# Bias rows by a transfer, distance products in pairs, low parts in another order: a graph network kernel on eight cores

## The chip, the cores and the metric

The kernel runs on the 8 cores of one Trainium2 chip. Each core works on two of the 16 graphs of the batch with its own copy of the weights; the cores exchange nothing. The metric is the device time of one execution in microseconds, taken on the slowest core. A profile shows one execution on the slowest core; the engines in it are PE (TensorE's products; PEld is its load of the stationary operand), DVE (VectorE), ACT (ScalarE), POOL (GpSimd) and SP (SyncE, which here only issues transfers).

## What is computed

For each graph there are 512 nodes with 128 features, `x`, and a symmetric adjacency matrix with ones on the diagonal. Two residual layers follow each other, each with a layer norm behind it:

```python
# layer 0
h = relu(bn1(conv1(x)));  x_conv = relu(bn2(conv2(h)) + x)        # conv1 of width 1, conv2 of width 17 over the nodes
s = x @ w_se.T + b_se                                             # 3 columns
dist = |s_n|^2 + |s_m|^2 - 2 s_n.s_m
A = exp(-dist) * adj;  x_nmp = A @ relu(x @ w_msg.T + b_msg)
r, z, n = GRU gates of [x_conv, x_nmp] and x
x = layernorm(x + (1 - z) * n + z * x)
# layer 1
zz = x @ W.T + bW;  e = leaky(ai_n + aj_m) where adj > 0          # graph attention with one head
x = layernorm(x + softmax(e) @ zz)
```

## The kernel before, in words

Everything of layer 0 is kept transposed, features on the 128 partitions and the 512 nodes along the row (N = 512). The nodes of one axis are cut into C = 4 chunks of 128 where they have to stand on the partitions. The two graphs g = 0 and 1 run through the same stages one behind the other, with the stages of the one woven into those of the other. There are no loops around this: each engine has one list of calls, written out by hand (VectorE's from line 1092, ScalarE's from 680, GpSimd's from 436, TensorE's from 1553, SyncE's from 265). Each call waits for the semaphores that it names and then issues its instructions, so the order on an engine is the order of its list, and an instruction that waits holds back all that stand behind it in that list.

**Accuracy.** Many products use the type fp32r: one with 512 columns takes 0.23 us of the chain (line 1222), one in plain fp32 0.86 (1356). To keep the accuracy an operand v is split into a high part (v rounded to fp32r, a copy by ScalarE) and a low part (v minus the high part, by VectorE or GpSimd), and a product becomes three: high times high, high times low, low times high (lines 1216 to 1218, 1222, 1223 and 1226). `wh` and `wl` are the parts of the weights, in the ranges "near", "far", "sums" and "hh"; `xh`, `xl` those of x; `hh`, `hl` those of the convolution's input; `AT_high`, `AT_low` those of the masked kernel matrix.

**The start.** SyncE issues the loads: x of graph 0, `first` (the weights of conv1, of the messages and of s), three transfers of conv2's taps, x of graph 1, the adjacency matrices and the later weights. ScalarE issues `cols` (all per-feature columns) and `row`, the biases that lie along a row: b_msg, b_se, bW and two scalars, 262 numbers in one partition. TensorE starts with products of zeros (line 1463), then conv1(0) (1482), then `rows_everywhere` (1473), which multiplies a column of ones by `row` and so puts the biases on all partitions of a PSUM bank; ScalarE copies that to `rows` (641) behind h_out(0) (493). Then come the message products (1493), whose results VectorE adds the bias to (`messages`, 814), and conv2.

**conv2.** Its 17 taps are worked off on even and odd nodes apart with differences and sums of taps, so that half of the products are shared by both. For graph 0 `conv2_shared_plain` takes sums of taps (made by VectorE's `sum_taps`, 1089, four calls) in plain fp32 (1512), with some plain even taps between them (1275), and, ahead of the last part, `uv_turn(0)` (1257). The later taps and all of graph 1 use the three products on split operands.

**Distances.** `distance_terms` (834 to 839, VectorE) and `distance_squares` (349 to 361, GpSimd, six instructions in a chain) build `uv` from the s part of the messages; TensorE turns it (1257), ScalarE copies it to U and V (594, 515), and one plain product per chunk gives minus the distances in the banks B_A and B_B in turn (1269). ScalarE's exponential goes to E (522), which has two chunk buffers, so that the exponential of chunk i waits for the mask of chunk i - 2. `mask_AT` (995) multiplies E by the adjacency to AT, and `aggregate(0)` (1356) multiplies the messages by AT. Graph 1 does this with split operands: `masked_high` (627), `masked_low` (850) and `aggregate_three` (1366, 1367 and 1369: for each chunk high times high, low times high, high times low).

**Behind that.** The gates (rz_hidden, rz_messages, conv_rz, n_sum, conv_n) need conv_sum, its ReLU xc (529) and the aggregate xn (536) with their low parts. Then the norm: y is turned, VectorE takes its statistics (923, 931), GpSimd raises the variance to the power -0.5 (`norm_scale`, 371, written to rstd), and VectorE makes z_att (`z_columns`, 951) and z (`z_rows`, 1057). TensorE spreads z_att over the partitions (1416), ScalarE applies the leaky ReLU (650), VectorE's `mask_scores` (1080) masks the scores and takes their row maximum, ScalarE's `exp_scores` (585) the exponential and its sum, TensorE turns the result (1438) and multiplies it by z (1451). At the end come the statistics of the second norm (972, 977), GpSimd's power (431), the outputs (ScalarE 677 for graph 0, VectorE 1041 for graph 1) and the stores: graph 0 in one piece on ScalarE's queue (631), graph 1 in two halves on SyncE's (282).

Of the kernel before, what the change touches and what calls it, by code (L numbers as in the profile page):

```python
# [20 lines left out]
ALU = mybir.AluOpType  # L21
ACT = mybir.ActivationFunctionType
# [4 lines left out]
def resnorm_kernel(nc, xT_dram, adj_dram, adjT_dram, w_dram, cols_dram, rows_dram, out_dram, TAPS, SE):  # L27
    G, D, N = xT_dram.shape
    P = 128
# [27 lines left out]
    with ctx:  # L57
# [42 lines left out]
        gru_half = sb("gru_half", [P, 3])  # L100
        row, ones = sb("row", [1, AUG + D + 2]), sb("ones", [1, P])
        rows = sb("rows", [P, AUG + D + 2])
# [24 lines left out]
        U, V = sb("U", [P, N], F32R), sb("V", [P, N], F32R)  # L127
        E, AT = sb("E", [P, 2, N]), sb("AT", [P, C, N])
        conv_sum = sb("conv_sum", [P, N])
# [76 lines left out]
        first_loaded, W_loaded = sem("first_loaded"), sem("W_loaded")  # L206
        cols_loaded, row_loaded = sem("cols_loaded"), sem("row_loaded")
        ones_set, rows_mm, rows_ready = sem("ones_set"), sem("rows_mm"), sem("rows_ready")
        x_loaded = [sem(f"x_loaded{g}") for g in range(G)]
# [45 lines left out]
        @block.sync  # L255
        def _(sp):
            w_at = FIRST - 1
            taps = w_dram[:, w_at:w_at + (EVEN + ODD) * D].rearrange("p (k o) -> p k o", o=D)
            hidden = w_dram[:, w_at + (EVEN + ODD) * D:w_at + (EVEN + ODD + 3) * D].rearrange("p (k o) -> p k o", o=D)
            gates = w_dram[:, w_at + (EVEN + ODD + 3) * D:w_at + (EVEN + ODD + 9) * D].rearrange("p (k o) -> p k o", o=D)  # L260

            def rows_of(adjacency, g):
                return adjacency[g].rearrange("(c p) m -> p c m", p=P)

            sp.dma_start(xT[:, 0, :], xT_dram[0]).then_inc(x_loaded[0], 16)
            sp.dma_start(first[:, 0:FIRST - 1], w_dram[:, 0:FIRST - 1]).then_inc(first_loaded, 16)
            sp.dma_start(raw_w[:, 0:NEAR, :], taps[:, 0:NEAR, :]).then_inc(taps_loaded[0], 16)
            sp.dma_start(raw_w[:, NEAR:FAR, :], taps[:, NEAR:FAR, :]).then_inc(taps_loaded[1], 16)
            sp.dma_start(raw_w[:, FAR:HH, :], taps[:, FAR:HH, :]).then_inc(taps_loaded[2], 16)
            sp.dma_start(xT[:, 1, :], xT_dram[1]).then_inc(x_loaded[1], 16)  # L270
            sp.dma_start(adjT[:, 0], rows_of(adjT_dram, 0)).then_inc(adjT_loaded[0], 16)
            sp.dma_start(raw_w[:, HH:TAP_SUM, :], hidden).then_inc(hidden_loaded, 16)
            sp.dma_start(gate_w[:], gates).then_inc(gates_loaded, 16)
            sp.dma_start(raw_W[:], w_dram[:, w_at + (EVEN + ODD + 9) * D:]).then_inc(W_loaded, 16)
            sp.dma_start(adj_in[:, 0], rows_of(adj_dram, 0)).then_inc(adj_loaded[0], 16)
            sp.dma_start(adjT[:, 1], rows_of(adjT_dram, 1)).then_inc(adjT_loaded[1], 16)
            sp.dma_start(adj_in[:, 1], rows_of(adj_dram, 1)).then_inc(adj_loaded[1], 16)

            out_rows = out_dram[G - 1].rearrange("(c p) d -> p c d", p=P)
            for first_chunk, end in ((0, C // 2), (C // 2, C)):  # L280
                sp.wait_ge(s[f"out_done{G - 1}"], end)
                sp.dma_start(out_rows[:, first_chunk:end, :], out_sb[:, G - 1, first_chunk:end, :]).then_inc(out_stored, 16)
            sp.wait_ge(out_stored, 16 * 3)


        @block.gpsimd
        def _(pool):
# [96 lines left out]
            def mask_AT(g, c):  # L384
                pool.wait_ge(s["E_done"], C * g + c + 1)
                pool.wait_ge(adjT_loaded[g], 16)
                if g:
                    pool.wait_ge(s["nmp_mm"], g)
                pool.tensor_tensor(AT[:, c, :], E[:, c % 2, :], adjT[:, g, c, :], ALU.mult).then_inc(s[f"AT_done{c}"], 1)

# [48 lines left out]
            distance_squares(0)  # L439
            weights_low("sums")  # L440
            fold_gate_biases()
# [22 lines left out]
        def _(act):  # L464
# [52 lines left out]
            def exp_dist(g, c):  # L517
                i = C * g + c
                act.wait_ge(s["dist_mm"], i + 1)
                if i >= 2:  # L520
                    act.wait_ge(s[f"AT_done{(i - 2) % C}"], (i - 2) // C + 1)
                act.activation(E[:, c % 2, :], (B_A, B_B)[c % 2][:], ACT.Exp).then_inc(s["E_done"], 1)  # L522

# [104 lines left out]

            def store(g):
                act.wait_ge(s[f"out_done{g}"], C)  # L630
                act.dma_start(out_dram[g].rearrange("(c p) d -> p c d", p=P), out_sb[:, g]).then_inc(out_stored, 16)

            def setup():

                act.dma_start(cols[:], cols_dram).then_inc(cols_loaded, 16)
                act.dma_start(row[:], rows_dram).then_inc(row_loaded, 16)

            def rows_out():

                act.wait_ge(rows_mm, 1)  # L640
                act.activation(rows[:], B_C[:, 0:AUG + D + 2], ACT.Copy).then_inc(rows_ready, 1)

# [39 lines left out]
            h_out(0)  # L682
            rows_out()
            weights_high("near")
            h_difference_high(0)
            shift_x(0)
            weights_high("far")
            message_relu(0)
            V_out(0)
            U_out(0)  # L690
            weights_high("sums")
            x_high(1)
# [34 lines left out]
            exp_scores(0, 1)  # L727
            exp_scores(0, 2)
            conv_relu(1)
            exp_scores(0, 3)  # L730
            aggregate_out(1)
# [29 lines left out]
            output(0, 3)  # L761
            store(0)


        @block.vector
        def _(dve):
            def setup():
                dve.memset(blank[:], 0.0).then_inc(blank_set, 1)  # L768
                dve.memset(ones[:], 1.0).then_inc(ones_set, 1)
                dve.memset(first[:, FIRST - 1:FIRST], 0.0).then_inc(pad_zeroed, 1)  # L770
# [17 lines left out]
            def fold_att_const():  # L788
                dve.wait_ge(rows_ready, 1)
                dve.wait_ge(att_const_mm, 1)  # L790
# [16 lines left out]
            def messages(g, k):  # L807

                dve.wait_ge(s["msg_mm"], 2 * g + k + 1)
                dve.wait_ge(rows_ready, 1)  # L810
                if g:
# [178 lines left out]
            def mask_AT(g, c):  # L990
                dve.wait_ge(s["E_done"], C * g + c + 1)
                dve.wait_ge(adjT_loaded[g], 16)
                if g:
                    dve.wait_ge(s["nmp_mm"], g)
                dve.tensor_tensor(AT[:, c, :], E[:, c % 2, :], adjT[:, g, c, :], ALU.mult).then_inc(s[f"AT_done{c}"], 1)  # L995

# [53 lines left out]
            def z_rows(k):  # L1050
# [3 lines left out]
                dve.wait_ge(s["z_mm"], k + 1)  # L1054
                dve.wait_ge(rows_ready, 1)
                for c in chunks(k):
# [35 lines left out]
            setup()  # L1092
            sum_taps(0)
            messages(0, 0)
            messages(0, 1)
            sum_taps(1)
            distance_terms(0)
            fold_att_const()
            x_low(0)
            sum_taps(2)  # L1100
            sum_taps(3)
            h_difference_low(0)
            weights_low("far")
            weights_low("near")
            messages(1, 0)
            shared_sum(0)
            mask_AT(0, 0)
            mask_AT(0, 1)
            centre_W()
            mask_AT(0, 2)  # L1110
# [29 lines left out]

            mask_AT(1, 3)
            z_columns(0)
            norm_shift(0)
            z_rows(0)
            masked_low(0)
            masked_low(1)
            mask_scores(0, 0)
            mask_scores(0, 1)
            mask_scores(0, 2)
            mask_scores(0, 3)  # L1150
            masked_low(2)
            conv_sum_up(1)
            masked_low(3)
            conv_low(1)
# [58 lines left out]
        def _(pe):  # L1213
# [254 lines left out]

            def rows_everywhere():

                pe.wait_ge(ones_set, 1)
                pe.wait_ge(row_loaded, 16)
                pe.matmul(B_C[:, 0:AUG + D + 2], ones[:], row[:], start=True, stop=True).then_inc(rows_mm, 1)

            def conv1(g):
                pe.wait_ge(first_loaded, 16)
                pe.wait_ge(x_loaded[g], 16)
                if g:  # L1480
                    pe.wait_ge(rows_ready, 1)
                pe.matmul(CONV1_BANK[g][:], first[:, 0:D], xT[:, g, :], start=True, stop=True).then_inc(s["conv1_mm"], 1)  # L1482
# [71 lines left out]
            conv1(0)  # L1554
            rows_everywhere()
            attention_bias()
            message(0, 0)
            message(0, 1)
            conv2_shared_plain(0)
            conv1(1)  # L1560
            distances(0, 0)
            distances(0, 1)
            message(1, 0)
            conv2_even(0, PLAIN_EVEN, EVEN)
            distances(0, 2)
            conv2_odd(0, 0, 2)
            message(1, 1)
            distances(0, 3)
            conv2_odd(0, 2, ODD)
# [11 lines left out]
            conv2_shared(1, 0, 6)  # L1581
            distances(1, 2)
            conv2_shared(1, 6, EVEN)
            distances(1, 3)
            conv2_even(1, 0, 3)
# [88 lines left out]
```

## Time and profile before

| | us |
|---|---|
| three runs | 75.6, 76.08, 82.31 |
| median of them | 76.08 |
| the profiled execution | 75.63 |
| its span, first to last instruction, slowest core | 73.8 |
| spans of the eight cores | 72.9 to 73.8 |
| busy: PE, DVE, ACT, POOL | 66.9, 54.9, 46.2, 23.8 |
| transfers | 7.24 MB |

The span is what the profile's views show, and the rest of the execution's time, 1.8 us, lies around it. A busy time is the sum of the engine's instructions on the slowest core; products overlap their neighbours, so a product's own duration is longer than its distance from the next one. One run, 82.31, lies far above the other two.

### The profile page before, as it was taken

The numbers are of one execution on the slowest core, as the hardware profiler recorded it, in microseconds if no ns is written. First come the engines' busy times: TensorE is split into PE (matmuls) and PEld (weight loads), VectorE is DVE, ScalarE is ACT, GpSimd is POOL, SyncE is SP. The second block draws the span as 40 slices with busy tenths as digits, with TensorE's granted clock in tenths as the row PEclk, the third lists the DMA queues.
The fourth block names the chain that finished last, engine by engine and source line by source line (L and its number), as shares of the span: only waits on it lengthen the run. The fifth ranks groups of instructions, "written<-read, shape, count | busy, mean of one in ns | idle before, by whom it ended". The sixth has DMA issues, their size and how long they took to land.

```text
span 73.8 us, 1437 instructions; the slowest of 8 cores (72.9 to 73.8 us)
## 1 busy us (share of the span) xinstructions
PE 66.9 (91%) x422; PEld 55.4 (75%) x422; DVE 54.9 (74%) x158; ACT 46.2 (63%) x90; POOL 23.8 (32%) x60
## 2 busy tenths in 40 slices
PE   3999999999999999999999999989999999999100
PEld 1343988869994487889999999579999898799000
DVE  5200899709999999959987799963299869999800
ACT  0634596399493690678667199696569299952700
POOL 5162871019998538000004200010000701218800
PEclk9999999999999999999999999999999999999985
DMA  0979999989999800000000000000000000000073
GB/s 0 254 129 229 292 311 327 276 198 371 346 295 246 310 23 0 0 4 0 0 0 9 0 4 0 0 0 0 0 0 9 0 0 4 0 0 0 0 206 78
DMA packets 4633, 7.24 MB, mean 98 GB/s; under 512 B 401, under 2 KB 1810, under 8 KB 4626
## 3 DMA queue, kind: packets, MB, share of 16 engines
q1 hardware_dynamic: 3952, 6.88, 31.7%
q10 hardware_dynamic: 674, 0.27, 1.5%
q8 instruction: 3, 0.05, 0.3%
q14 instruction: 4, 0.03, 0.1%
HBM read 6.63 MB, written 0.52 MB: 97 GB/s over the span
## 4 chain that ended last, share of the span: by engine, by line
PE 77%; DVE 14%; POOL 2%; issue 2%; DVEq 0%
PE bank L1451 10%; PE bank L1216 6%; PE bank L1217 6%; PE bank L1218 6%; PE bank L1512 5%; PE bank L1463 5%; PE bank L1356 5%; PE bank L1438 4%; PE bank L1226 4%; PE bank L1222 4%; PE bank L1223 4%; PE bank L1482 3%; DVE AT_low L850 3%; PE bank L1493 3%; PE bank L1269 3%; DVE attention_space L1080 2%
## 5 line engine op out<-in xcount | busy, mean ns | idle before, releaser
L1216 PE MATMUL bank<-hh,wh 128*128 128x256 f32 x39 | 11.2, 287 | 0.0
L1217 PE MATMUL bank<-hl,wh 128*128 128x256 f32 x39 | 11.0, 282 | 0.0
L1218 PE MATMUL bank<-hh,wl 128*128 128x256 f32 x39 | 11.0, 282 | 0.0
L371 POOL TENSOR_TENSOR rstd<-mv,half_power 128x2 f32<-128x2 f32 (+1 forms) x3 | 2.8, 927 | 18.4 <-DVE mv L931 18.4
L1451 PE MATMUL bank<-z,attention_space 128*128 128x128 f32 x64 | 8.3, 278 | 0.1
L1451 PEld LDWEIGHTS bank<-z,attention_space 128*128 128x128 f32 x64 | 7.6, 192 | 0.5 <-DVE attention_space L1037 0.3
L1217 PEld LDWEIGHTS bank<-hl,wh 128*128 128x128 f32 x39 | 7.4, 189 | 0.2
L1216 PEld LDWEIGHTS bank<-hh,wh 128*128 128x128 f32 x39 | 7.4, 190 | 0.0
L1218 PEld LDWEIGHTS bank<-hh,wl 128*128 128x128 f32 x39 | 7.4, 189 | 0.0
L995 DVE TENSOR_TENSOR AT<-E,adjT 128x512 f32<-128x512 f32 x8 | 7.1, 891 | 0.1
L522 ACT ACTIVATE E<-bank 128x512 f32<-128x512 f32 x8 | 4.6, 587 | 2.4 <-PE bank L1269 1.4
L585 ACT ACTIVATE attention_space<-attention_space,neg_max 128x513 f32<-128x513 f32 x8 | 5.7, 730 | 0.1
L1089 DVE TENSOR_TENSOR attention_space<-attention_space 128x256 f32<-128x256 f32 x4 | 1.9, 483 | 5.2 <-DMA attention_space<-weights_dram 5.2
L1080 DVE CUSTOM_DVE_ANT_0 attention_space<-attention_space,adj_in 128x512 f32<-128x512 f32 x8 | 5.1, 685 | 0.6 <-ACT attention_space L663 0.6
L375 POOL TENSOR_TENSOR wl<-attention_space,wh 128x1024 fp32r<-128x1024 f32 (+1 forms) x2 | 3.9, 1934 | 5.0 <-ACT wh L474 5.0
L650 ACT ACTIVATE attention_space<-bank,z_att 128x512 f32<-128x512 f32 x6 | 3.8, 690 | 1.7 <-PE bank L1416 1.7
L1463 PE MATMUL bank<-blank 128*128 128x512 bf16 x8 | 3.6, 631 | 1.2 <-DVE blank L768 1.2
L1438 PE MATMUL bank<-ident,attention_space 128*128 128x128 f32 x32 | 4.4, 277 | 0.0
L1512 PE MATMUL bank<-h,attention_space 128*128 128x256 f32 x16 | 4.4, 393 | 0.0
L474 ACT ACTIVATE wh<-attention_space 128x1024 fp32r<-128x1024 f32 (+2 forms) x4 | 3.8, 942 | 0.8 <-DMA attention_space<-weights_dram 0.8
L882 DVE SCALAR_TENSOR_TENSOR q<-tr,ghb 128x256 f32<-128x256 f32 (+1 forms) x3 | 1.5, 514 | 3.2 <-ACT tr L553 3.2
L1438 PEld LDWEIGHTS bank<-ident,attention_space 128*128 128x128 f32 x32 | 3.5, 141 | 0.4 <-ACT attention_space L585 0.4
(167 smaller groups left out, 184.0 us busy)
## 6 DMA issues: line engine op xcount, KB each, us to landing
adjT<-adjT_dram SPq DMA_DIRECT2D x2, 1024.0 KB, 13.6
adj_in<-adj_dram SPq DMA_DIRECT2D x2, 1024.0 KB, 15.5
attention_space<-weights_dram SPq DMA_DIRECT2D x1, 576.0 KB, 7.5
xT<-xT_dram SPq DMA_DIRECT2D x2, 256.0 KB, 5.6
attention_space<-weights_dram SPq DMA_DIRECT2D x2, 256.0 KB, 6.1
gate_w<-weights_dram SPq DMA_DIRECT2D x1, 384.0 KB, 10.8
out_dram<-out_sb ACTq DMA_DIRECT2D x1, 256.0 KB, 2.7
out_dram<-out_sb SPq DMA_DIRECT2D x2, 128.0 KB, 3.2
```

The costliest lines, as they stand in the source:

```text
L375: pool.tensor_tensor(wl[:, RANGE[name], :], raw_of(name), wh[:, RANGE[name], :].bitcast(F32), ALU.subtract).then_inc(split[name], 1)
L522: act.activation(E[:, c % 2, :], (B_A, B_B)[c % 2][:], ACT.Exp).then_inc(s["E_done"], 1)
L585: act.activation(scores[:, c, :], leaked[:, c, :], ACT.Exp, bias=neg_max[:, c:c + 1], scale=-1.0, accum_out=den[:, g, c:c + 1]).then_inc(s ...
L995: dve.tensor_tensor(AT[:, c, :], E[:, c % 2, :], adjT[:, g, c, :], ALU.mult).then_inc(s[f"AT_done{c}"], 1)
L1080: dve.tensor_tensor_reduce(out=leaked[:, c, 0:N], in0=leaked[:, c, 0:N], in1=no_edge[:, g, c, :], scale=-1.0, scalar=-SINK, op0=ALU.add, o ...
L1216: pe.matmul(out, w[0], r[0], start=start, stop=False)
L1217: pe.matmul(out, w[0], r[1], start=False, stop=False)
L1218: return pe.matmul(out, w[1], r[0], start=False, stop=stop)
L1438: last = pe.transpose(chunk(bank, m), scores[:, c, m * P:(m + 1) * P], ident[:])
L1451: last = pe.matmul(out_chunk(g, c), pT[:, c, m * P:(m + 1) * P], z[:, g, m, :], start=False, stop=m == C - 1, skip_group_check=True)
L1463: pe.matmul(bank[:], blank[:, 0:P], blank[:], start=True, stop=True)
L1512: last = pe.matmul(B_Z[:, 0:HALF], raw_sums[:, a, :], odd_h(a), start=a == 0, stop=a == ODD - 1)
```

## The change

The biases along a row come as 128 equal rows, made on the host, and one transfer puts them on all partitions; it is issued on ScalarE's queue at the place where ScalarE copied them before. The spreading product, the column of ones and the semaphores between them go. E has four chunk buffers in the place of two, and the distance products stand in pairs in TensorE's list. VectorE takes weights_low("sums") from GpSimd, ScalarE's weights_high("sums") stands before message_relu(0), x_low(0) and sum_taps(1) move, and so do masked_low(0), (2) and (3), exp_scores(0, 3) and message(1, 0). Graph 0 is stored in two halves, the first on SyncE's queue.

```diff
-        row, ones = sb("row", [1, AUG + D + 2]), sb("ones", [1, P])
-        E, AT = sb("E", [P, 2, N]), sb("AT", [P, C, N])
+        E, AT = sb("E", [P, C, N]), sb("AT", [P, C, N])
...
# SyncE, stores
-            out_rows = out_dram[G - 1].rearrange("(c p) d -> p c d", p=P)
-            for first_chunk, end in ((0, C // 2), (C // 2, C)):
-                sp.wait_ge(s[f"out_done{G - 1}"], end)
-                sp.dma_start(out_rows[:, first_chunk:end, :], out_sb[:, G - 1, first_chunk:end, :]).then_inc(out_stored, 16)
-            sp.wait_ge(out_stored, 16 * 3)
+            for g, first_chunk, end in ((0, 0, C // 2), (G - 1, 0, C // 2), (G - 1, C // 2, C)):
+                sp.wait_ge(s[f"out_done{g}"], end)
+                sp.dma_start(out_dram[g].rearrange("(c p) d -> p c d", p=P)[:, first_chunk:end, :],
+                             out_sb[:, g, first_chunk:end, :]).then_inc(out_stored, 16)
+            sp.wait_ge(out_stored, 16 * 4)
...
# GpSimd
             distance_squares(0)
-            weights_low("sums")
             fold_gate_biases()
...
# ScalarE
-                if i >= 2:
-                    act.wait_ge(s[f"AT_done{(i - 2) % C}"], (i - 2) // C + 1)
-                act.activation(E[:, c % 2, :], (B_A, B_B)[c % 2][:], ACT.Exp).then_inc(s["E_done"], 1)
+                if g:
+                    act.wait_ge(s[f"AT_done{c}"], g)
+                act.activation(E[:, c, :], (B_A, B_B)[c % 2][:], ACT.Exp).then_inc(s["E_done"], 1)
...
-                act.dma_start(row[:], rows_dram).then_inc(row_loaded, 16)
-            def rows_out():
-                act.wait_ge(rows_mm, 1)
-                act.activation(rows[:], B_C[:, 0:AUG + D + 2], ACT.Copy).then_inc(rows_ready, 1)
+            def load_rows():
+                act.dma_start(rows[:], rows_dram).then_inc(rows_loaded, 16)
...
             h_out(0)
-            rows_out()
+            load_rows()
             weights_high("near")
             h_difference_high(0)
             shift_x(0)
             weights_high("far")
+            weights_high("sums")
             message_relu(0)
             V_out(0)
             U_out(0)
-            weights_high("sums")
...
             exp_scores(0, 2)
+            exp_scores(0, 3)
             conv_relu(1)
-            exp_scores(0, 3)
...
-            store(0)
+            store(0, C // 2, C)
# VectorE; the waits for rows_ready become waits for rows_loaded
             sum_taps(0)
+            sum_taps(1)
             messages(0, 0)
             messages(0, 1)
-            sum_taps(1)
             distance_terms(0)
             fold_att_const()
-            x_low(0)
             sum_taps(2)
             sum_taps(3)
             h_difference_low(0)
             weights_low("far")
             weights_low("near")
+            weights_low("sums")
+            shared_sum(0)
             messages(1, 0)
-            shared_sum(0)
             mask_AT(0, 0)
             mask_AT(0, 1)
+            x_low(0)
             centre_W()
...
             mask_AT(1, 3)
+            masked_low(0)
             z_columns(0)
             norm_shift(0)
             z_rows(0)
-            masked_low(0)
             masked_low(1)
+            masked_low(2)
             mask_scores(0, 0)
             mask_scores(0, 1)
             mask_scores(0, 2)
             mask_scores(0, 3)
-            masked_low(2)
+            masked_low(3)
             conv_sum_up(1)
-            masked_low(3)
...
# TensorE
-                pe.matmul(B_C[:, 0:AUG + D + 2], ones[:], row[:], start=True, stop=True).then_inc(rows_mm, 1)
...
             conv1(0)
-            rows_everywhere()
             attention_bias()
             message(0, 0)
             message(0, 1)
             conv2_shared_plain(0)
             conv1(1)
+            message(1, 0)
             distances(0, 0)
             distances(0, 1)
-            message(1, 0)
             conv2_even(0, PLAIN_EVEN, EVEN)
             distances(0, 2)
+            distances(0, 3)
             conv2_odd(0, 0, 2)
             message(1, 1)
-            distances(0, 3)
             conv2_odd(0, 2, ODD)
...
             distances(1, 2)
+            distances(1, 3)
             conv2_shared(1, 6, EVEN)
-            distances(1, 3)
...
# host
-    rows = rows[None]
+    rows = np.broadcast_to(rows, (D, rows.size))
```

## Rows read from the trace of the kernel before

**Rows 1.** Busy time by stretch: PE, PEld, DVE, ACT, POOL; PEclk, DMA share, GB/s

```profile
9.00:10.00 1.00, 1.00 (x6) 0.87 (x5) 0.96 (x7) 1.00 (x3) 0.75 (x3) 1.00 0.99 332
```

**Rows 2.** Waits: in total, how often, longest

```profile
DVE msg_raw L814 <- PE bank L1493: 2.5, 1, 2.5
...
PEld bank L1369 <- DVE AT_low L850: 1.1, 2, 0.7
```

**Rows 3.** The chain that ended last, 7 to 24 us: start, length, piece

```profile
8.51 1.04 PE bank L1512 x4
...
13.55 0.44 PE bank L1257 x4
...
22.24 3.43 PE bank L1356 x8
```

**Rows 4.** Timeline of 6 to 11 us: start, duration, engine, line

```profile
6.41 0.78 PE L1473 MATMUL bank<-row,ones 1*128 1x262 f32 x2
6.52 0.78 ACT L493 ACTIVATE h<-bank,bn_shift,bn_scale 128x512 f32<-128x512 f32 x1 [2.03 <-PE bank L1482]
...
7.57 0.69 DVE L1089 TENSOR_TENSOR attention_space<-attention_space 128x256 f32<-128x256 f32 x1 [5.19 <-DMA attention_space<-weights_dram]
...
8.19 0.80 DVE L814 TENSOR_TENSOR msg_raw<-bank,rows 128x264 f32<-128x264 f32 x2
...
9.06 0.32 POOL L349 TENSOR_TENSOR s_sq<-msg_raw 128x12 f32<-128x12 f32 x1 [0.33 <-DVE msg_raw L814]
...
11.00 0.29 POOL L361 TENSOR_SCALAR uv<-uv 128x8 f32<-128x8 f32 x1
```

**Rows 5.** DMA issues: queue, count, size, median us from issue to landing

```profile
out_dram<-out_sb ACTq DMA_DIRECT2D x1, 256.0 KB, 2.7
out_dram<-out_sb SPq DMA_DIRECT2D x2, 128.0 KB, 3.2
...
first<-weights_dram SPq DMA_DIRECT2D x1, 129.5 KB, 3.0
raw_W<-weights_dram SPq DMA_DIRECT2D x1, 64.0 KB, 10.5
cols<-columns_dram ACTq DMA_DIRECT2D x1, 8.5 KB, 3.3
```

**Rows 6.** DMA queues, 0 to 4 us: ScalarE's (q10), packets, MB

```profile
q10 hardware_dynamic: 146, 0.01, 2.7%
```

**Rows 7.** Timeline of 16 to 23 us: GpSimd's conversion and VectorE's masks

```profile
16.25 2.41 POOL L375 TENSOR_TENSOR wl<-attention_space,wh 128x1024 fp32r<-128x1024 f32 x1 [4.96 <-ACT wh L474]
...
17.73 2.08 DVE L995 TENSOR_TENSOR AT<-E,adjT 128x512 f32<-128x512 f32 x2
...
22.14 1.16 DVE L995 TENSOR_TENSOR AT<-E,adjT 128x512 f32<-128x512 f32 x1
```

**Rows 8.** Timeline of 39 to 49 us: around rstd and the second aggregation

```profile
39.56 0.65 DVE L995 TENSOR_TENSOR AT<-E,adjT 128x512 f32<-128x512 f32 x1
39.73 1.39 POOL L371 TENSOR_TENSOR rstd<-mv,half_power 128x4 f32<-128x4 f32 x1 [10.48 <-DVE mv L931]
...
41.15 0.60 DVE L951 SCALAR_TENSOR_TENSOR z_att<-bank,rstd,att_const 128x2 f32<-128x2 f32 x4 [0.94 <-POOL rstd L371]
...
45.27 0.40 PE L1366 MATMUL bank<-AT_high,msg_high 128*128 128x512 f32 x1
...
48.42 0.50 PE L1369 MATMUL bank<-AT_low,msg_high 128*128 128x512 f32 x1 [0.29 <-DVE AT_low L850]
```

**Rows 9.** Timeline of 66 to 68 us: a power on GpSimd, VectorE beside it

```profile
66.78 1.04 POOL L431 TENSOR_TENSOR rstd<-mv,half_power 128x4 f32<-128x4 f32 x1
67.09 0.16 DVE L1064 SCALAR_TENSOR_TENSOR stats<-den 128x4 f32<-128x4 f32 x1
```

**Rows 10.** Timeline of 68 to 71 us: outputs and stores

```profile
68.14 1.50 ACT L677 ACTIVATE out_sb<-bank,shift,rstd 128x128 f32<-128x128 f32 x4 [1.00 <-POOL shift L427]
...
69.70 1.02 SPq L282 DMA_DIRECT2D out_dram<-out_sb  x2
```

More of the change, by code:

```diff
@@ L206, in resnorm_kernel @@
         first_loaded, W_loaded = sem("first_loaded"), sem("W_loaded")
-        cols_loaded, row_loaded = sem("cols_loaded"), sem("row_loaded")
-        ones_set, rows_mm, rows_ready = sem("ones_set"), sem("rows_mm"), sem("rows_ready")
+        cols_loaded, rows_loaded = sem("cols_loaded"), sem("rows_loaded")
         x_loaded = [sem(f"x_loaded{g}") for g in range(G)]
@@ L388, in mask_AT @@
                     pool.wait_ge(s["nmp_mm"], g)
-                pool.tensor_tensor(AT[:, c, :], E[:, c % 2, :], adjT[:, g, c, :], ALU.mult).then_inc(s[f"AT_done{c}"], 1)
+                pool.tensor_tensor(AT[:, c, :], E[:, c, :], adjT[:, g, c, :], ALU.mult).then_inc(s[f"AT_done{c}"], 1)
             def x_low(g):
@@ L627, in masked_high, with store @@
                 act.activation(AT_high[:, c, :], AT[:, c, :], ACT.Copy).then_inc(s[f"AT_high_done{c}"], 1)
-            def store(g):
-                act.wait_ge(s[f"out_done{g}"], C)
-                act.dma_start(out_dram[g].rearrange("(c p) d -> p c d", p=P), out_sb[:, g]).then_inc(out_stored, 16)
+            def store(g, first, end):
+                act.wait_ge(s[f"out_done{g}"], end)
+                act.dma_start(out_dram[g].rearrange("(c p) d -> p c d", p=P)[:, first:end, :],
+                              out_sb[:, g, first:end, :]).then_inc(out_stored, 16)
             def setup():
                 act.dma_start(cols[:], cols_dram).then_inc(cols_loaded, 16)
-                act.dma_start(row[:], rows_dram).then_inc(row_loaded, 16)
-            def rows_out():
-                act.wait_ge(rows_mm, 1)
-                act.activation(rows[:], B_C[:, 0:AUG + D + 2], ACT.Copy).then_inc(rows_ready, 1)
+            def load_rows():
+                act.dma_start(rows[:], rows_dram).then_inc(rows_loaded, 16)
             def leaky(g, c):
@@ L768, in setup @@
                 dve.memset(blank[:], 0.0).then_inc(blank_set, 1)
-                dve.memset(ones[:], 1.0).then_inc(ones_set, 1)
                 dve.memset(first[:, FIRST - 1:FIRST], 0.0).then_inc(pad_zeroed, 1)
@@ L788, in fold_att_const @@
             def fold_att_const():
-                dve.wait_ge(rows_ready, 1)
+                dve.wait_ge(rows_loaded, 16)
                 dve.wait_ge(att_const_mm, 1)
@@ L809, in messages @@
                 dve.wait_ge(s["msg_mm"], 2 * g + k + 1)
-                dve.wait_ge(rows_ready, 1)
+                dve.wait_ge(rows_loaded, 16)
                 if g:
@@ L994, in mask_AT @@
                     dve.wait_ge(s["nmp_mm"], g)
-                dve.tensor_tensor(AT[:, c, :], E[:, c % 2, :], adjT[:, g, c, :], ALU.mult).then_inc(s[f"AT_done{c}"], 1)
+                dve.tensor_tensor(AT[:, c, :], E[:, c, :], adjT[:, g, c, :], ALU.mult).then_inc(s[f"AT_done{c}"], 1)
             def x_low(g):
@@ L1054, in z_rows @@
                 dve.wait_ge(s["z_mm"], k + 1)
-                dve.wait_ge(rows_ready, 1)
+                dve.wait_ge(rows_loaded, 16)
                 for c in chunks(k):
@@ L1479, in conv1 @@
                 pe.wait_ge(x_loaded[g], 16)
-                if g:
-                    pe.wait_ge(rows_ready, 1)
                 pe.matmul(CONV1_BANK[g][:], first[:, 0:D], xT[:, g, :], start=True, stop=True).then_inc(s["conv1_mm"], 1)
```

3 lines of the change are left out of this document (removed).

## Prediction

> **What bounds the kernel now.** I read the busy times by stretch first, then the waits, the chain that ended last, the timeline of the places that the change touches, and the DMA issues. TensorE is busy for the whole of the stretch from 9 to 10 us [rows 1], and so it is in every stretch from 2 to 45 us; its order of work is written out by hand, so the time is TensorE's work plus the stalls in it. Of each edit I therefore ask whether it moves a start of TensorE. The waits name one stall of weight: the products of the second aggregation (L1369) wait for low parts of AT [rows 2]. ScalarE's exponentials wait for VectorE's masks in the same view, but TensorE goes on beside that. Behind TensorE's last product come VectorE's output and the stores. All sums are against the profiled execution: 75.63 us, its span of 73.8 and 1.8 around it. It is 0.45 below the median of the runs shown (76.08).
>
> **Bias rows by a transfer.** Before, one row arrives early, TensorE spreads it (a pair from 6.41) and ScalarE copies it out; the first message sums follow at 8.19 [rows 4]. The edit takes away the 0.78 us pair on TensorE. That gives little: the first shared taps stand at 8.51 in the chain [rows 3], and they need a tap sum that ends at 7.57 + 0.69 = 8.26 [rows 4], so at most 0.25 us.
>
> It can cost more. The new transfer (128 x 262 floats, 134 KB) is issued on ScalarE's queue only behind h_out(0), which ends at 6.52 + 0.78 = 7.30 [rows 4]. Call its time to landing L and its landing R = 7.30 + L. No row shows a transfer on this queue at this moment. Floor: 2.7, the 256 KB store on the same queue at the end; ceiling: 10.5, raw_W's 64 KB, issued on SP 1.3 us earlier behind SP's backlog [rows 5]. In the first 4 us a transfer on ScalarE's queue did not stand behind SP's: the 146 packets of its two loads all lie within 0 to 4 us [rows 6]. So I take a value near the floor. `first`, of the same size, took 3.0, and cols, on ScalarE's queue, 3.3 [rows 5]; to their mean, 3.15, I add 0.4 for half instead of all of the 332 GB/s that the core draws at 9 to 10 us [rows 1] (134 KB in 0.8 instead of 0.4). That gives L = 3.6 and R = 10.9.
>
> Queued on VectorE behind the waiting message sum are both message sums, distance_terms(0), fold_att_const and tap sums 2 and 3. The two message sums take 0.80; GpSimd's squares follow, whose end at 11.00 + 0.29 is 2.30 behind that of the message sums, 8.99 [rows 4]. TensorE's turn of uv can then start at R + 3.1, where it stood at 13.55 [rows 3]. It is late by D = R - 10.45, or 0.45 us for my R, and early by up to 0.25 if R is below 10.2. Tap sum 2 comes earlier than that, some 2 us behind R (an estimate from the same stretch), and sets no second price. The 0.45 goes through to the end, since TensorE has no idle time behind it. ScalarE, after the issue, waits for the near taps in any case, so the issue costs nothing there; should it take an issue of SP's longest kind, the conversion of the taps still comes ahead of its readers, which stand behind R.
>
> **Low parts of weights and of x, tap sums.** weights_low("sums") goes from GpSimd, where it took 2.41, to VectorE, where I estimate half of that, 1.2. The two masks that ran against it took 2.08 together [rows 7], against 0.65 for one at 39.56 [rows 8], so some 0.8 comes back. Tap sum 1 moves ahead of the message sums (0.4, an estimate from the 0.69). From the message sums to the end of graph 0's last mask VectorE needed 22.14 + 1.16 - 8.19 = 15.1 us [rows 4, 7], 2.5 of it idle for messages(1, 0) [rows 2]: 12.6 of work, and with + 1.2 - 0.8 - 0.4 again 12.6. From R = 10.9 on it ends at 23.5, if no idle time is left. TensorE's fourth mask product is due at 22.24 + 3 x 0.86 = 24.8 [rows 3], 25.3 with the 0.45. So the late rows use up the idle time that would cover this move, and 1.8 us of room remains. Bounds 0 and a loss of 0.5 (the masks blocked again by GpSimd, now h_difference(1)); value 0. If the cover were gone, aggregate(0) would wait for AT.
>
> **Pairs and four kernel buffers.** The same distance products run at other places of TensorE's queue. The exponentials no longer wait for masks, and of TensorE's products none hung on that. Bounds: a loss of one exponential, about 0.6 by the page's group of them, if a pair's second product came too soon, and 0; value 0, since a conv1 and a message product stand ahead of the first pair.
>
> **Low parts of late AT.** The four starts of L1366 should be 0.69 apart. The first is at 45.27, so the last low product would start at 45.27 + 3 x 0.69 + 0.46 = 47.80; it starts at 48.42 [rows 8]: 0.62 lost. In the new order masked_low(0) stands in VectorE's 0.94 us wait for rstd [rows 8], masked_low(2) fills the place that (0) leaves ahead of the four mask_scores, masked_low(3) has the place that (2) had, and conv_sum_up keeps its own. All four are then ready before TensorE asks. exp_scores(0, 3) ahead of conv_relu(1) fills ScalarE's wait there; xn comes earlier by about the same half microsecond. Nothing of TensorE's is late next before the gates, whose operands come earlier with it. Bounds of the gain 0 and 0.62; I take 0.62.
>
> Whether that gap is free depends on GpSimd. rstd (128 x 4) took 1.39 beside mask_AT(1, 3) [rows 8], and its like 1.04 at 66.78, so GpSimd waited some 0.35 for VectorE; but a VectorE operation with two SBUF inputs took 0.16 in the middle of the latter [rows 9]. A power under way does not hold VectorE up by this row, and masked_low(0) fits. The Trainium skill, SBUF — State Buffer (section SBUF: two separate sides), says that the two engines share a port pair under an exclusive lock, which whoever starts first keeps for the whole instruction while the other fully blocks. The masks beside the conversion agree with it (2.08), the 0.16 does not. By the row the gain is 0.62; by that rule the gap isn't free, which is a rival below.
>
> **Graph 0 stored in halves.** The first half can go on SP when two of ScalarE's outputs are done, at 68.14 + 0.75 = 68.9, ahead of graph 1's stores from 69.70 [rows 10]; ScalarE's store shrinks to 128 KB. The SP stores take 3.2 to landing, ScalarE's 2.7 [rows 5]. The gain lies between 0 and 0.5 (an SP store as fast as the other). 128 KB less to share the end with is 0.4 us at 332 GB/s [rows 1]; as the last store also waits on its own packets I take 0.35. Behind SP's new wait are only graph 1's stores, due later.
>
> **Sum.** 75.63 + 0.45 - 0.62 - 0.35 = 75.11, or 75.1. With L from 3.1 to 4.1 its own range is 74.6 to 75.6.
>
> **Rivals.**
> Rows in time (L of 2.7 to 2.9, the tail at its good end): 75.63 - 0.25 - 0.62 - 0.50 = 74.26, or 74.3. For it: the 2.7 and 3.0 of the DMA issues. Against: the floor comes from a quieter moment.
>
> Rows behind SP's backlog, the slower one: VectorE stands in messages(0, 0). With L = 10.5, R = 17.8 and D = 7.35: 75.63 + 7.35 - 0.97 = 82.0. Nothing is gained from L = 4.1 on (D = 0.97), and from L = 5.6 (D = 2.48) it is over 2% slower. For it: raw_W. Against: the 146 packets.
>
> Low part blocked: masked_low(0) waits for rstd's end, 39.73 + 1.39 = 41.12, and takes 0.65; z_columns starts at 41.77 instead of 41.15 [rows 8]. TensorE's turn of z_att follows with no room that I can show, so it stalls by 0.62: 75.7. The same time results if another operand is due at 48.42 and the low parts change nothing; I count the two as one.
>
> **How the numbers follow.** A change of 2%, 1.5 us, is about what a measurement of this kernel can tell from no change; the bounds are 74.1 and 77.1. Chances: forecast 0.40, rows in time 0.28, low part blocked or of no use 0.15, rows late 0.17. Rows in time lies 0.2 above the lower bound, and VectorE's shorter masks could carry it over: of its 0.28 and the forecast's early side I put 0.22 below the bound. Of rows late I put 0.16 above the upper one, since L is long once the backlog counts. The rest, 0.62, is within 2%. The range goes from 73.9 to 76.8; it leaves out most of the late rows and a thin part of the early ones.
>
> **What would show it.** Right: the rows land about 3.6 after issue, the first message sum starts near 10.9, TensorE's turn of uv near 14.0; L1369 waits for no AT_low; z_columns still follows rstd; TensorE's last product ends some 0.2 earlier, and the last store lands in about 2.9. Wrong: rows that land after 11.4, z_columns behind masked_low(0), or a wait for AT in aggregate(0).

## Result and profile after the change

The changed kernel is slower: 81.97 and 82.13 us beside 75.5 to 76.1 before, a ratio of 1.082 (95% interval 1.075 to 1.090). This ratio and those below leave out executions over 1.5% above a kernel's fastest, and those in which one die is over 1% slower than the other at a lower granted clock. The profiled execution took 81.97 us, with a span of 80.1 on core 7. The prediction, 75.1 with a range up to 76.8, was wrong; what happened is the rival that it called "rows behind SP's backlog".

The chain that ended last answers to [rows 3]; its columns are start, length and piece:

```profile
6.73 8.35 DMA rows<-rows_dram
...
15.52 0.43 DVE msg_raw L812
...
16.65 0.34 DVE attention_space L1087
17.04 2.07 PE bank L1505 x4
...
19.42 1.02 PE bank L1256 x4
20.44 1.71 PE bank L1505 x4
22.14 1.67 PE bank L1475 x2
```

A transfer now stands in it where TensorE stood. TensorE's turn of uv (L1256) starts at 19.42 instead of 13.55. The pieces after it are long too: 1.02 for four transposes that took 0.44 in [rows 3], and 2.07 for four products of L1505, the line that was L1512 and took 1.04 there.

The DMA issues of the same profile, beside [rows 5] (queue, count, size, median us from issue to landing):

```profile
out_dram<-out_sb SPq DMA_DIRECT2D x3, 128.0 KB, 2.1
...
rows<-rows_dram ACTq DMA_DIRECT2D x1, 131.0 KB, 8.3
first<-weights_dram SPq DMA_DIRECT2D x1, 129.5 KB, 3.4
out_dram<-out_sb ACTq DMA_DIRECT2D x1, 128.0 KB, 2.1
raw_W<-weights_dram SPq DMA_DIRECT2D x1, 64.0 KB, 11.7
```

The rows took 8.3 us, not 3.6. On the eight cores it was 7.3 to 8.3. The view of DMA queues by stretch shows where these went. ScalarE's queue, q10, has no packet in 6 to 10 us, though the issue is at 6.73. The lines below are 10 to 12 us (q10), then 12 to 14 us (SP's q1 and q10), then 14 to 16 us (q10); columns are packets, MB and share of the transfer engines' time:

```profile
q10 hardware_dynamic: 21, 0.02, 3.7%
...
q1 hardware_dynamic: 285, 0.55, 79.5%
q10 hardware_dynamic: 115, 0.11, 21.1%
...
q10 hardware_dynamic: 8, 0.01, 0.8%
```

So some 4 us pass before a packet of the rows ends, and then its 144 packets take another 4, since SP's are served between them. The Trainium skill, DMA: Bandwidth & Descriptors (section Issuing engines are not separate DMA queues), says that transfers started by different engines run on the same 16 transfer engines and interleave, whoever started them. The 285 and 115 packets of one stretch agree with it.

The waits (total, how often, longest) and the timeline from 15 us show who stood still:

```profile
POOL s_sq L348 <- DVE msg_raw L812: 7.1, 1, 7.1
DVE msg_raw L812 <- DMA rows<-rows_dram: 6.7, 1, 6.7
ACT wh L472 <- DVE attention_space L1087: 6.1, 1, 6.1
...
PE bank L1505 <- DVE attention_space L1087: 5.2, 1, 5.2
```

```profile
15.18 0.77 DVE L812 TENSOR_TENSOR msg_raw<-bank,rows 128x264 f32<-128x264 f32 x2 [6.70 <-DMA rows<-rows_dram]
17.04 2.07 PE L1505 MATMUL bank<-h,attention_space 128*128 128x256 f32 x4 [5.22 <-DVE attention_space L1087]
17.86 3.62 DVE L979 TENSOR_TENSOR wl<-attention_space,wh 128x1152 fp32r<-128x1152 f32 x3
18.09 1.22 POOL L360 TENSOR_SCALAR uv<-uv 128x8 f32<-128x8 f32 x1
```

The message sums wait 6.70 us for the rows. The tap sums queued behind them on VectorE (L1087) make TensorE and ScalarE wait. GpSimd's last square took 1.22 beside VectorE's low parts of the weights, where it had 0.29 [rows 4]. In busy times by stretch (columns as in [rows 1]) TensorE's clock falls after this wait:

```profile
12.00:17.00 5.00, 0.00 (x0) 0.00 (x0) 1.76 (x9) 0.00 (x0) 0.82 (x3) 0.98 1.02 350
17.00:21.00 4.00, 3.66 (x10) 2.53 (x11) 4.00 (x5) 2.10 (x3) 3.76 (x6) 0.50 0.95 255
21.00:24.00 3.00, 3.00 (x9) 1.70 (x8) 1.23 (x2) 1.17 (x3) 0.76 (x2) 0.56 0.99 346
```

TensorE does nothing from 12 to 17 us, and then gets 0.50, its 1.2 GHz level, until some 24 us. That is why its pieces took twice their time.

The two parts that were to gain did so. The timeline around rstd and of the stores, beside [rows 8] and [rows 10]:

```profile
47.73 1.38 POOL L370 TENSOR_TENSOR rstd<-mv,half_power 128x4 f32<-128x4 f32 x1 [12.67 <-DVE mv L929]
48.12 0.69 DVE L848 TENSOR_TENSOR AT_low<-AT,AT_high 128x512 fp32r<-128x512 f32 x1
49.15 0.60 DVE L949 SCALAR_TENSOR_TENSOR z_att<-bank,rstd,att_const 128x2 f32<-128x2 f32 x4 [0.34 <-POOL rstd L370]
...
55.77 0.39 PE L1368 MATMUL bank<-AT_low,msg_high 128*128 128x512 f32 x1
...
76.25 1.74 SPq L280 DMA_DIRECT2D out_dram<-out_sb  x3
```

masked_low(0) runs at 48.12 within rstd, z_att follows rstd's end, and the last low product (L1368) starts with no wait.

Three marks of the timeline divide the profiled spans into four stretches: the start of TensorE's turn of uv, its first split product (L1215; L1216 before), and its last group of z products (L1450; L1451 before).

| stretch, us | before | after | rows early | low parts and tail alone |
|---|---|---|---|---|
| start to turn of uv | 13.39 | 19.42 | 14.12 | 13.49 |
| to first split product | 3.04 | 5.14 | 3.12 | 3.03 |
| to last z products | 50.12 | 49.27 | 49.24 | 49.37 |
| to the end of the span | 7.25 | 6.27 | 6.32 | 6.81 |
| span | 73.8 | 80.1 | 72.8 | 72.7 |

After against before: +6.03 + 2.10 - 0.85 - 0.98 = +6.3. The last two columns are experiments below.

### The profile page after: what moved, and what is told of

It reads as the page before. It is cut to its first block, busy times and chain, and to the rows that moved or that the text cites. A ratio compares the mean times of both kernels' runs of the same rounds, so it can differ in the third digit from the quotient of the medians.

```text
span 80.1 us, 1429 instructions; the slowest of 8 cores (76.9 to 80.1 us)
## 1 busy us (share of the span) xinstructions
PE 68.9 (86%) x420; PEld 56.7 (71%) x420; DVE 55.4 (69%) x158; ACT 45.9 (57%) x89; POOL 24.8 (31%) x59
## 4 chain that ended last, share of the span: by engine, by line
PE 79%; DMA 10%; DVE 5%; issue 1%; DVEq 0%; ACT 0%
DMA rows<-rows_dram 10%; PE bank L1450 9%; PE bank L1215 8%; PE bank L1216 8%; PE bank L1217 8%; PE bank L1505 5%; PE bank L1475 4%; PE bank L1462 4%; PE bank L1355 4%; PE bank L1437 4%; PE bank L1221 4%; PE bank L1225 4%; PE bank L1222 4%; PE bank L1268 2%; PE bank L1393 2%; PE bank L1256 2%
## 5 line engine op out<-in xcount | busy, mean ns | idle before, releaser
L1215 PE MATMUL bank<-hh,wh 128*128 128x256 f32 x39 | 11.2, 287 | 0.0
L1216 PE MATMUL bank<-hl,wh 128*128 128x256 f32 x39 | 11.0, 281 | 0.0
L1505 PE MATMUL bank<-h,attention_space 128*128 128x256 f32 x16 | 6.1, 520 | 5.2 <-DVE attention_space L1087 5.2
L1450 PE MATMUL bank<-z,attention_space 128*128 128x128 f32 x64 | 8.3, 278 | 0.1
L1505 PEld LDWEIGHTS bank<-h,attention_space 128*128 128x128 f32 x16 | 3.8, 258 | 6.3 <-DVE attention_space L1087 5.6
L1450 PEld LDWEIGHTS bank<-z,attention_space 128*128 128x128 f32 x64 | 7.6, 192 | 0.5 <-DVE attention_space L1035 0.3
L1215 PEld LDWEIGHTS bank<-hh,wh 128*128 128x128 f32 x39 | 7.4, 189 | 0.2
L1216 PEld LDWEIGHTS bank<-hl,wh 128*128 128x128 f32 x39 | 7.4, 189 | 0.2
L812 DVE TENSOR_TENSOR msg_raw<-bank,rows 128x264 f32<-128x264 f32 x4 | 1.6, 427 | 8.1 <-DMA rows<-rows_dram 6.7
L993 DVE TENSOR_TENSOR AT<-E,adjT 128x512 f32<-128x512 f32 x8 | 5.8, 740 | 0.5 <-ACT E L520 0.4
L1087 DVE TENSOR_TENSOR attention_space<-attention_space 128x256 f32<-128x256 f32 x4 | 1.7, 446 | 5.3 <-DMA attention_space<-weights_dram 5.3
```

Source lines behind the costliest of these rows:

```text
L993: dve.tensor_tensor(AT[:, c, :], E[:, c, :], adjT[:, g, c, :], ALU.mult).then_inc(s[f"AT_done{c}"], 1)
L1215: pe.matmul(out, w[0], r[0], start=start, stop=False)
L1216: pe.matmul(out, w[0], r[1], start=False, stop=False)
L1450: last = pe.matmul(out_chunk(g, c), pT[:, c, m * P:(m + 1) * P], z[:, g, m, :], start=False, stop=m == C - 1, skip_group_check=True)
L1505: last = pe.matmul(B_Z[:, 0:HALF], raw_sums[:, a, :], odd_h(a), start=a == 0, stop=a == ODD - 1)
```

## Experiments

Ratios are against the kernel before on the same chip, with a 95% interval; a time is the median of all executions of a run, where nothing else is said.

**Rows early.** The transfer is issued in ScalarE's setup.

```diff
             setup()
+            load_rows()
             x_high(0)
             h_out(0)
-            load_rows()
```

> The changed kernel with one edit: the rows' transfer is issued in ScalarE's setup, right behind cols, at about 1.2 us. Theory A (a transfer issued near 7 us meets a transfer system that is already full, and that alone makes its 8.3 us): 3 to 4.5 us to landing, VectorE does not wait for it, no idle TensorE at 12 to 17 us and no half clock, time 73.5 to 74.7 (75.6 less 0.6 for the low parts and 1.0 for the end, give or take the start). Theory B (the transfer itself is slow, 128 rows of 1048 bytes): about 8 us to landing also here, first message sum near 9.5. Theory C (the other early moves cost too): landing in time, but TensorE late at 14 to 24 us and a time of 75.5 or more.

Measured: 74.42 us, ratio 0.981 (0.977 to 0.985).

```profile
1.18 0.46 ACTq L638 DMA_DIRECT2D rows<-rows_dram  x1
...
5.30 2.08 PE L1475 MATMUL bank<-xT,first 128*128 128x512 f32 x2 [0.53 <-DMA first<-weights_dram]
...
8.72 0.43 DVE L812 TENSOR_TENSOR msg_raw<-bank,rows 128x264 f32<-128x264 f32 x1 [0.64 <-PE bank L1486]
```

These timeline lines show the price and the gain: the rows land after 4.4 us, the first sum waits for TensorE and not for them, and conv1 starts at 5.30 instead of 4.56, since `first` now takes 4.1 us instead of 3.0. One moved line turns 8% slower into some 2% faster. The late rows are the whole loss.

**Rows spread by TensorE.** The changed kernel with the biases as before (one row, a product with ones, a copy by ScalarE).

```diff
-                act.dma_start(rows[:], rows_dram).then_inc(rows_loaded, 16)
+                act.wait_ge(rows_mm, 1)
+                act.activation(rows[:], B_C[:, 0:AUG + D + 2], ACT.Copy).then_inc(rows_loaded, 16)
...
             conv1(0)
+            rows_everywhere()
```

> The changed kernel with the biases spread by TensorE as before (one row early, product with a column of ones, copy by ScalarE); all the rest of the change stays. Theories A and B: the loss is gone, 73.8 to 74.9. Theory C: 75.5 or more, with waits of TensorE between 12 and 26 us.

Measured: 74.32 us, ratio 0.980 (0.976 to 0.984), the same as with early rows. So an early transfer, with its price at conv1, is worth nothing over TensorE's spreading.

**Late rows alone.** The kernel before with only the late transfer.

```diff
-                act.wait_ge(rows_mm, 1)
-                act.activation(rows[:], B_C[:, 0:AUG + D + 2], ACT.Copy).then_inc(rows_ready, 1)
+                act.dma_start(rows[:], rows_dram).then_inc(rows_loaded, 16)
...
             conv1(0)
-            rows_everywhere()
```

> The kernel before with the late rows' transfer alone. Theories A and B: transfer 7 to 9 us, TensorE idle some 4 to 5 us behind 12 us and then at half clock; 82 to 84.5, that is above the changed kernel by what low parts and end give it (1.0 to 1.7). Theory C: clearly less, below 80.

Measured: 83.85 us, ratio 1.107 (1.103 to 1.112). The rows took 8.5 us from 6.48, and VectorE waited 9.1 for them. The part alone costs 8 us or more where I had put 0.45; nothing else of the change is needed for it.

**SP holds back its third adjacency.** Is it SP's issue under way, or what SP has issued already?

```diff
+            sp.wait_ge(rows_loaded, 16)
             sp.dma_start(adjT[:, 1], rows_of(adjT_dram, 1)).then_inc(adjT_loaded[1], 16)
```

> The changed kernel with one wait more: SyncE issues the second half of the adjacency (adjT of graph 1 and what follows) only when the rows have landed; the 1 MB of adj_in of graph 0 is still issued ahead of the rows. Theory A1 (the rows stand behind SyncE's issue that is stuck, 2.86 us for adjT of graph 1): 3.5 to 5 us to landing, time 74 to 76. Theory A2 (the transfer engines have some 3 MB queued ahead and share their time, whoever issues): 7 us or more, time 80 or more.

Measured: 82.13 us in one execution, the rows 8.2 us from 6.47. SP's long issues (two, from 7.25 to 13.94 us in the kernel after) are not the cause: without them the transfer is as slow.

**SP holds back all adjacency.** All that SP issues from 3.5 us on then comes behind the rows.

```diff
+            sp.wait_ge(rows_loaded, 16)
             sp.dma_start(adjT[:, 0], rows_of(adjT_dram, 0)).then_inc(adjT_loaded[0], 16)
```

> The changed kernel; SyncE issues everything from adjT of graph 0 on (about 4.7 MB) only when the rows have landed, so that at the rows' issue only the rest of the taps and x of graph 1 are queued. Theory A2 (what is queued ahead on the transfer engines makes the 8 us): 3 to 5 us to landing, first message sum at 10 to 11.5, no half clock, time 74.5 to 77 (later loads may be missed further on). Theory A3 (a transfer on ScalarE's queue at that time is slow whatever is queued): 7 us or more, time above 80.

Measured: 78.44 us in one execution. The rows took 5.3 us from 6.31 (4.3 to 5.4 on the eight cores) and landed at 11.6. That is 3 us less, in the direction that the theory of transfers already queued expected, though just outside its 3 to 5. The first packet of the rows came 1.5 to 3.2 us behind the issue by core, where it came 3.5 to 4.7 behind it in the kernel after: so what SP issues from 3.5 us on lengthens both the wait for the first packet and the time from there to the last; adjacency and the later weights are held back together here, and not told apart. The landing still took more than 3.6: the queue ahead was shorter, not empty (0.83 of SP's 1.77 MB had moved at the rows' issue). The wait on TensorE shrank to 2.01 us, and still the clock fell (14 to 20 us by stretch):

```profile
14.00:16.00 2.00, 0.80 (x5) 0.37 (x4) 2.00 (x3) 1.50 (x2) 1.91 (x3) 0.94 0.97 319
16.00:18.00 2.00, 2.00 (x7) 1.58 (x7) 1.97 (x2) 1.01 (x2) 2.00 (x2) 0.50 1.00 238
18.00:20.00 2.00, 2.00 (x7) 1.18 (x6) 0.75 (x1) 0.69 (x2) 0.25 (x2) 0.70 0.95 227
```

I had not expected that of a wait of 2 us. The length of this one wait doesn't decide it: in the same execution core 2 waited 0.93 us at this place and had 0.50 from 16 to 18 us, while core 1 waited 1.54 and kept 1.00.

**The wait filled.** The changed kernel with 22 products of zeros on TensorE ahead of its wait.

```diff
                         pe.matmul(B_Z[:, 0:HALF], raw_w[:, tap_even(ODD), :], odd_h(ODD), start=False, stop=False)
+                        warm_up(B_HN, 22)
```

> The changed kernel with 22 products of zeros (128 x 512, bf16, their result is never read) on TensorE ahead of its wait for tap sum 2, some 4.7 us at full clock: TensorE waits as long but is not idle. Theory D (the idle time brings the half clock, and that is some 3.4 of the 8 us): the granted clock stays at 1.0, the plain products behind the wait take 0.9 for four and not 2.07, time 78 to 79.5. Rival E (the products behind the wait are slow for another reason, transfers or GpSimd): time stays at 81.5 to 82.5.

Measured: 80.59 us, ratio 1.063 (1.058 to 1.067), though the rows landed later (9.1 us from 6.52). Windows of 16 to 20 us and the turn of uv:

```profile
16.00:18.00 2.00, 1.81 (x9) 0.81 (x8) 1.93 (x10) 0.02 (x1) 1.12 (x5) 1.00 0.97 301
18.00:20.00 2.00, 0.80 (x5) 0.36 (x4) 2.00 (x3) 1.56 (x2) 1.91 (x3) 1.00 1.05 289
```

```profile
19.96 0.60 PE L1256 MATMUL bank<-ident,uv 128*48 128x128 f32 x4 [1.21 <-issue]
...
23.08 0.28 PE L1215 MATMUL bank<-hh,wh 128*128 128x256 f32 x1
```

The clock stays at 1.00 and the stretch from uv to the first split product is 3.12 again instead of 5.14: 2.0 us. I expected 3.4, and a time below 79.5. From L1505 (L1506 here) to the turn of uv it is 2.38 us either way: at full speed TensorE waits 1.21 us there for GpSimd's squares, so the slow clock cost nothing in that part.

**Low parts alone, tail alone, both.** The kernel before with masked_low and exp_scores(0, 3) in the new order; with graph 0 stored in halves; with both.

```diff
             mask_AT(1, 3)
+            masked_low(0)
             z_columns(0)
             norm_shift(0)
             z_rows(0)
-            masked_low(0)
             masked_low(1)
+            masked_low(2)
...
-            conv_relu(1)
             exp_scores(0, 3)
+            conv_relu(1)
```

```diff
-            store(0)
+            store(0, C // 2, C)
...
-            for first_chunk, end in ((0, C // 2), (C // 2, C)):
+            for g, first_chunk, end in ((0, 0, C // 2), (G - 1, 0, C // 2), (G - 1, C // 2, C)):
```

> The kernel before with the order of the low parts and of exp_scores(0, 3) alone. My step of the prediction: 0.62 less, 75.0 to 75.3, the four products of the aggregation 0.68 apart, no wait for AT_low. Rival (low part blocked by the power on GpSimd): z_columns later by 0.6, 75.5 to 75.8.

> The kernel before with graph 0 stored in halves alone. By the changed kernel's profile: from the last output's start to the end 3.8 instead of 4.8, time 74.6 to 74.9 (1.0 less). By the prediction's step: 75.2 to 75.4 (0.35 less). Rival (the end is set by the latency of the last store alone): 75.7.

> The kernel before with two parts of the change alone: the low parts of the late blocks sooner, and graph 0 stored in halves. Apart they measured -0.63 and -0.77. Theory P (the other edits, which are pairs, four buffers, weights and x low parts sooner, are worth nothing): the sum, -1.4, so 74.2 to 74.5, the same as the changed kernel with early or spread rows (74.42 and 74.32). Theory Q (the early moves gain): this run is 0.3 or more slower than those two, 74.7 or above. Theory R (the early moves cost): 0.3 or more faster, 74.0 or below.

Measured: 75.21 (ratio 0.992, 0.988 to 0.995), a gain of 0.63; 75.04 (0.990, 0.987 to 0.993), a gain of 0.77; and 74.58 (0.981, 0.976 to 0.986). Both together reach the ratio of the changed kernel with early rows, 0.981. So pairs, four buffers and the low parts of weights and x moved sooner are worth nothing that these runs can tell.

**Rows one step sooner**, behind x_high(0):
```diff
             x_high(0)
+            load_rows()
             h_out(0)
-            load_rows()
```

> The changed kernel with the rows issued on ScalarE's queue one step sooner, behind the copy of x instead of behind the first hidden layer (issue at about 3.7 us instead of 6.7). Theory A2 (time to landing grows with what SP has already put on the transfer engines): between 4.4 (issue at 1.2) and 8.3 (issue at 6.7), about 6, so landed at 9.5 to 10; the message sums wait 1 to 2 us, TensorE's first half of conv2 is followed by up to 1 us of idle time, and the first transfer is back at 3.0 us, so the convolution starts 0.7 sooner. Time 74 to 75.5. Theory A1' (a late transfer of ScalarE's queue takes 8 us whatever lies ahead of it): landed at 12, time 78 to 79, as where SP held its adjacency back (78.4).

Measured: 80.81 us, ratio 1.065 (1.057 to 1.072). Issued at 4.48 on the slowest core, the rows took 9.4 us, longer than from 6.73, and landed at 13.9. The 6 us that I expected by the moment of the issue falls, and so does a fixed 8, beside the 5.3 above. The first packets came about 4 us after the issue again. What these runs have in common is what SP issues from its first adjacency block on (3.51): with that under way the rows took 7.1 to 9.4 us at either moment, with it held back at most 5.4. On cores 1 and 7 of this run the rows were issued at 3.47 and 3.48, just ahead of that block, and still took 8.4 and 9.0 us: what follows at once behind them counts too. Two cores show what the clock costs: cores 1 and 4 got their rows within 0.25 us of each other, but only one lost its clock. Core 1 first, then core 4; L812, L1505 and L1215, with a window each:

```profile
11.97 0.77 DVE L812 TENSOR_TENSOR msg_raw<-bank,rows 128x264 f32<-128x264 f32 x2 [2.96 <-DMA rows<-rows_dram]
13.83 1.17 PE L1505 MATMUL bank<-h,attention_space 128*128 128x256 f32 x4 [1.19 <-DVE attention_space L1087]
...
19.33 0.28 PE L1215 MATMUL bank<-hh,wh 128*128 128x256 f32 x1
...
16.00:18.00 2.00, 1.79 (x10) 1.41 (x11) 2.00 (x3) 1.13 (x3) 2.00 (x3) 1.00 0.94 295
```

```profile
11.72 0.77 DVE L812 TENSOR_TENSOR msg_raw<-bank,rows 128x264 f32<-128x264 f32 x2 [3.20 <-DMA rows<-rows_dram]
13.58 1.18 PE L1505 MATMUL bank<-h,attention_space 128*128 128x256 f32 x4 [2.00 <-DVE attention_space L1087]
...
21.73 0.28 PE L1215 MATMUL bank<-hh,wh 128*128 128x256 f32 x1
...
16.00:18.00 2.00, 2.00 (x7) 1.62 (x8) 2.00 (x2) 0.96 (x2) 2.00 (x2) 0.50 0.96 267
```

Core 1 was idle for 1.19 us and kept 1.00; core 4 was idle for 2.00 and fell to 0.50. It reached the first split product 2.40 us later with rows that came 0.25 earlier, so the clock was worth 2.65 us there.

**Rows on SP's queue**, between the last taps and the second x.

```diff
+            sp.dma_start(rows[:], rows_dram).then_inc(rows_loaded, 16)
             sp.dma_start(xT[:, 1, :], xT_dram[1]).then_inc(x_loaded[1], 16)
...
-            load_rows()
```

> The changed kernel with the rows on SP's own queue, between the last taps and the second x (issue at about 3.05 us, all later transfers of SP 0.45 later). In one queue the packets go in order, so the rows land with their neighbours: the second x, issued at 3.05, took 5.8 us with early rows, so the rows land at 8 to 9, and the taps ahead of them are not touched. Theory A2: no wait of the message sums above 0.7 us, no fall of the clock, 73.7 to 74.5, at or a little below the version with the rows first (74.42), since the first transfer keeps its 3.0 us. Rival: the later transfers, moved by 0.45 and by 131 KB, make adjacency late and it is 75 or above.

Measured: ratio 1.022 (1.014 to 1.030), from executions of 77.27 and 78.03 us. The rows took 7.6 to 8.7 us by core and landed at 10.7 to 11.7; the message sums waited 2.2 to 3.4 us for them, and on cores 0 and 6 the clock fell to 0.50, which I had not expected. My 5.8 was misread: it is the middle of two transfers of x, 3.4 and 8.1, of which the first has nothing ahead of it. So the order within one queue did not help: the rows stood behind 1.1 MB of taps (two loads of 256 KB and one of 576).

## Why the prediction was wrong

- **The time to landing L, the step that failed.** It took L near its floor (3.6) on the ground of [rows 6], the 146 packets within 0 to 4 us. Those two loads were issued at 0.73 and 1.18 us, before SP's first taps (1.63), so they say nothing of a transfer issued at 6.73. Measured: 8.3 after, 8.5 with the edit alone, 5.3 with adjacency held back, 4.4 from 1.18. The row that bore on the moment was the ceiling, raw_W of [rows 5]; SP's backlog reached ScalarE's queue too: 3 of the 8.3 us go when all that SP issues from 3.5 us on is held back.
- **R + 3.1, too small.** With R = 6.73 + 8.35 = 15.08 the prediction's own formula gives 18.2 for the turn of uv; it started at 19.42. Of the 1.2, 1.06 is GpSimd: its squares end 3.36 behind the message sums (19.31 and 15.95), not 2.30. Late rows moved them beside VectorE's low parts of the weights, and L360 took 1.22 within the 3.62 of L979. With early rows core 6 shows the same (1.31, started within L979), while on cores 3, 4, 5 and 7 L360 started ahead of L979 and took 0.26 to 0.29. The Trainium skill, SBUF — State Buffer (section SBUF: two separate sides), says that the two engines lock each other out of a shared port; these rows agree. The power on GpSimd doesn't: masked_low(0), with two SBUF inputs, ran its 0.69 us from 48.12 in the middle of rstd's 1.38, and there the measurement decides.
- **"0.45 goes through to the end", a price missing.** A wait was priced as its own length. TensorE stood idle 5.22 us for tap sum 2, which the prediction said sets no second price, and that cost 2.0 to 2.1 us more, the clock at 1.2 GHz until 24 us; the filled wait (2.0) and the two cores (2.65) show it.
- **The rival came near for other reasons.** Its 82.0 used L = 10.5. With L = 8.3 its formula gives 75.63 + 4.63 - 0.97 = 79.3; 1.2 of squares and 2.1 of clock, less 0.6 that the tail gave beyond its 0.35, make 82.0. That its figure was met is luck.
- **The issue**, put behind h_out(0)'s end (7.30), went at 6.73, the start of that activation. What those 0.57 us are worth, no run shows.
- **Low parts of late AT: right in size.** 0.62 predicted, 0.63 alone, and the gap beside rstd was free, as [rows 9] had it. The rival of a blocked low part fell.
- **Tail: mis-sized.** 0.35 predicted with a bound of 0.5; 0.77 alone (0.5 to 1.0 by its interval). With it SP's stores took 2.4 us to landing instead of 3.2, and ScalarE's 2.5 instead of 2.7; I had let an SP store become only as fast as ScalarE's. The part that returns from run to run is this gap: 0.5 to 0.6 us in the three runs that store graph 0 in one piece, at most 0.3 in the others. What makes up the rest of the 0.77 stays open.
- **Pairs, buffers, weights and x: 0 predicted, 0 measured** within the intervals, some 0.4 us. TensorE's stretch from the first split product to the last z products is 49.24 with them and 49.37 without.
- **The removed spreading product: at most 0.25, not shown apart.** Early rows and rows by TensorE take the same time, but the early rows also pay 0.7 us at conv1.

No version beat 74.3 us. Three reach it within their spread: early rows, rows by TensorE, and the kernel before with the low parts and the tail. Of the 4 us ahead of the rows' first packet, what SP issues from 3.5 us on makes up 1 to 2; what fills the rest stays open, since no run here empties the transfer engines at 6.7 us.

## What to carry to other kernels

Price a new load by a row of the same moment, not of the same size or queue: look at what all queues have outstanding when it is issued and get right behind it, and issue small operands that many engines wait for ahead of the large loads. When a wait reaches TensorE, look at the granted clock of the stretch behind it before calling the wait's length its price. And after one good and one bad part are bundled, time each alone: here 1.4 us of gain lay under 8 of loss.

## What the runs showed of the hardware

- Idle time of 2.0 us on TensorE, after full use, was followed by half its clock on one core and in one other run, while 1.19 kept it at 1.00. With adjacency held back it fell on one core after 0.93 and stayed on another after 1.54, so the length of one wait doesn't foretell it. With half the clock over most of it, the same stretch took 5.14 to 5.89 us instead of 3.12.
- A load of 131 KB took 4.4 us when issued at 1.18, 9.4 at 4.48 and 8.3 at 6.73: the issue 2.25 us sooner landed 1.2 us sooner only (13.9 and 15.1).
- A DMA issue queued on ScalarE behind an activation left at that activation's start (6.73 beside 6.72, and within 0.02 us of it on all eight cores), not at its end.
